# Three sparse sums over graph edges: dense tiles of edges with a list of pairs, and a deeper gather buffer

## What was changed

Edges are sorted without padding into 416 tiles, so a tile can hold edges of several blocks. A list of 440 pairs (tile, block) is built in the sort; a sum gathers each tile once and runs one one-hot, matmul and add for each pair. The one-hot compares the record's whole target number less 128 times the block. The gather takes its row numbers straight from the records, into a ring of 32 tiles; SyncE passes on the landings in order through one semaphore. ScalarE and TensorE read tile, block and buffer of the pairs into registers, four pairs at a time. Sums without a count use 256 columns instead of 258, and unweighted one-hots have no multiplication. In the sort TensorE places 200 columns of records instead of 192, and GpSimd sends the other 216.

```diff
-ET = -(-((EDGES + NB * (P - 1)) // P) // UN) * UN
+PAIRS = EC + NB - 1
+DEEP = 32
+GB = 16
-BYPE = 192
+BYPE = 200
...
 def segment_sum(...)
+            WIDE = AW if counted else D
...
+                def load(eng, row, pair, n, lo, hi):
+                    _, vals = nc.values_load_multi_w_load_instructions(
+                        m[row, ds(pair, n)], engines=(eng,), min_val=lo, max_val=hi)
+                    return vals
...
 sync
+                    def relay(first, last):
...
+                        with sp.Fori(max(first, 1), last) as t:
+                            for b in range(GB):
+                                sp.wait_ge(s_g[b], t * 16 + 16)
+                                sp.sem_inc(s_done, 1)
...
 gpsimd
-                            if b % 4 == 0:
-                                pool.wait_ge(s_fld, t * 2 + (b // 4 + 1))
-                            at_least(pool, s_seg, (t - 1) * UN + (b + 1))
-                            pool.nop(nofuse=True)
-                            pool.indirect_dma_start(G[:, b, 0:D], None, table[:, :],
-                                                    bass.IndirectOffsetOnAxis(idx[:, b // 4, b % 4:b % 4 + 1], 0))\
-                                .then_inc(s_g[b], 16)
+                    for t in range(EC):
+                        if t % (GB // 2) == 0:
+                            at_least(pool, s_done, t - GB // 2)
+                        at_least(pool, s_seg, t - DEEP + NB)
+                        a = t % DEEP * AW
+                        pool.indirect_dma_start(G[:, a:a + D], None, table[:, :],
+                                                bass.IndirectOffsetOnAxis(recs[:, t + 1, 0:1].bitcast(i32), 0))\
+                            .then_inc(s_g[t % GB], 16)
...
 vector
+                        dve.wait_ge(s_wl, t * UN + (b + 1))
...
-                        a = acc[:, ds(blk * AW, AW)]
-                        dve.tensor_tensor(a, a, banks[b][:, 0:AW], ALU.add).then_inc(s_acc, 1)
+                        a = acc[:, ds(at, WIDE)]
+                        dve.tensor_tensor(a, a, banks[b][:, 0:WIDE], ALU.add).then_inc(s_acc, 1)
...
 scalar
-                            r = recs[:, ds(t * UN + 4 * h, 4), :]
-                            act.copy(idx[:, h, :], r[:, :, 0].bitcast(i32)).then_inc(s_fld, 1)
-                            at_least(act, s_hot, (t - 1) * UN + (4 * h + 4))
-                            act.copy(wl[:, 4 * h:4 * h + 4, :], r[:, :, 1:3]).then_inc(s_wl, 1)
+                            tile = load(mybir.EngineType.Activation, GATHERS, t * UN + 4 * h, 4, 1, EC)
+                            blk = load(mybir.EngineType.Activation, BLOCK, t * UN + 4 * h, 4, 0, NB)
+                            for j in range(4):
+                                b = 4 * h + j
+                                at_least(act, s_hot, (t - 1) * UN + (b + 1))
+                                r = recs[:, ds(tile[j], 1), :].rearrange("p a f -> p (a f)")
+                                if which == 0:
+                                    act.copy(wl[:, b, 0:1], r[:, 1:2])
+                                act.activation(wl[:, b, 1:2], r[:, 2:3], ACT.Identity,
+                                               bias=minus[:, ds(blk[j], 1)]).then_inc(s_wl, 1)
...
 tensor
-                            pe.wait_ge(s_g[b], t * 16 + 16)
+                            tile = load(mybir.EngineType.PE, GATHERS, t * UN + 4 * h, 4, 1, EC)
+                            at = load(mybir.EngineType.PE, DEEP_AT, t * UN + 4 * h, 4, 0, (DEEP - 1) * AW)
+                            for j in range(4):
+                                b = 4 * h + j
+                                pe.wait_ge(s_hot, t * UN + (b + 1))
+                                at_least(pe, s_acc, (t - 1) * UN + (b + 1))
+                                pe.wait_ge(s_done, tile[j])
+                                pe.matmul(banks[b][:, 0:WIDE], hot[:, b, :], G[:, ds(at[j], WIDE)],
+                                          start=True, stop=True)\
+                                    .then_inc(s_seg, 1)
```

## The computation

```python
edge_index = jnp.stack([src, dst])            # 53125 edges, 3125 nodes, 256 features
x = x + _L0_gnn_ref(_layernorm(x), src, dst, edge_weight, W, b)   # segment_sum(w * x[dst], src), then a linear layer
x = x + _L0_ffn_ref(_layernorm(x)[None], ...)[0]                  # mixture of 8 experts, 2 per token
x = x + _L1_gnn_ref(_layernorm(x), edge_index, ...)               # two SAGE layers:
#   agg = segment_sum(x[src], dst); cnt = segment_sum(1, dst); agg / max(cnt, 1) @ Wl.T + bl + x @ Wr.T
x = x + _L1_ffn_ref(_layernorm(x)[None], ...)[0]                  # mixture of 16 experts, 2 per token, with a layer norm
```

## Where the time went without the edit

| | |
|---|---|
| time, median of 3 runs | 3526.41 us (3525.89 to 3528.32) |
| the profiled execution, its own time | 3528.89 us |
| its span in the trace | 3527.1 us |
| PE busy | 2726.8 us, 77% |
| GpSimd (POOL) busy | 2145.9 us, 61% |
| DVE busy | 1754.1 us, 50% |
| ACT busy | 528.2 us, 15% |
| gathers of the three sums | 1320, starting between 400.1 and 3028.3 us |

### Profiler output for the unedited kernel

The page is one execution under the profiler, slowest core; times in us unless marked ns, Lnnn a source line. Parts: engine busy times, 40 slices in busy tenths (PEclk is TensorE's granted clock), DMA queues, the critical chain, the costliest instruction groups (busy, mean ns, idle before and its releaser), DMA issues. The chain is left out here.

```text
span 3527.1 us, 49553 instructions
## 1 busy us (share of the span) xinstructions
PE 2726.8 (77%) x7754; PEld 1487.7 (42%) x7755; DVE 1754.1 (50%) x4727; ACT 528.2 (15%) x1914; POOL 2145.9 (61%) x2210
## 2 busy tenths in 40 slices
PE   2999788787875999980587787799798887569980
PEld 1444333333364666650233333344333333346650
DVE  8678455555453222214455555432555555543338
ACT  1444100000030222220000000011000000102220
POOL 3777577777676777775577777400677777214430
PEclk9999755666566999995566657699556657559995
DMA  2100133334412111112434443300333334321113
GB/s 66 39 2 2 58 127 125 128 125 138 107 44 75 34 33 34 33 27 75 153 116 129 128 128 116 80 16 18 104 104 105 104 104 129 61 102 63 62 56 108
DMA packets 136908, 287.68 MB, mean 82 GB/s; under 512 B 48929, under 2 KB 79243, under 8 KB 133398
## 3 DMA queue, kind: packets, MB, share of 16 engines
q0 software_dynamic: 95072, 205.14, 20.8%
q1 hardware_dynamic: 35062, 75.17, 5.9%
q10 hardware_dynamic: 6720, 6.77, 0.6%
HBM read 248.34 MB, written 38.58 MB: 81 GB/s over the span
## 5 line engine op out<-in xcount | busy, mean ns | idle before, releaser
L663 PE MATMUL bank<-seg_table_G,seg_table_hot 128*128 128x258 f32 x2640 | 1370.3, 634 | 473.8 <-DMA seg_table_G<-table,seg_table_idx 363.4
L573 POOL DMA_INDIRECT seg_table_G<-table,seg_table_idx x1320 | 1252.8, 949 | 697.3 <-issue 329.9
L663 PEld LDWEIGHTS bank<-seg_table_G,seg_table_hot 128*128 128x128 f32 x2640 | 614.7, 282 | 1229.2 <-DVE wbuf L612 627.9
L605 DVE TENSOR_SCALAR seg_table_hot<-iota_row,seg_table_wl 128x128 f32<-128x128 f32 x1320 | 486.7, 369 | 498.6 <-PE bank L663 347.2
L612 DVE TENSOR_TENSOR wbuf<-wbuf,bank 128x258 f32 x1320 | 559.3, 424 | 280.5 <-PE bank L663 271.1
L193 POOL DMA_INDIRECT records<-rec,pos_dst x416 | 405.5, 975 | 126.8 <-issue 126.8
L999 PE MATMUL bank<-wbuf,ff_hT 128*128 x1408 | 326.4, 381 | 8.0 <-ACT ff_hT L1032 3.5
L343 PE MATMUL bank<-wbuf 128*128 128x440 f32 x768 | 292.8, 543 | 48.9 <-ACT wbuf L317 48.9
L981 PE MATMUL bank<-wbuf,ff_xT 128*128 x704 | 327.9, 601 | 2.4 <-DVE ff_xT L1045 1.5
L193 POOL DMA_INDIRECT records<-wbuf x224 | 254.6, 1137 | 115.5 <-issue 69.2
L648 ACT COPY seg_table_idx<-seg_table_recs 128x4 int32 (+1 forms) x330 | 64.9, 197 | 1591.3 <-DMA seg_table_G<-table,seg_table_idx 1526.8
(11 more groups left out here) (216 smaller groups left out, 1745.9 us busy)
## 6 DMA issues: line engine op xcount, KB each, us to landing
seg_table_G<-table,seg_table_idx POOLq DMA_INDIRECT x1320, 2.7
wbuf<-in_m_w SPq DMA_DIRECT2D x8, 2048.0 KB, 8.7
wbuf<-in_m_w SPq DMA_DIRECT2D x16, 1024.0 KB, 13.8
slots_y<-ff_y SPq DMA_DIRECT2D x56, 128.0 KB, 1.7
records<-rec,pos_dst POOLq DMA_INDIRECT x416, 2.1
table<-wbuf SPq DMA_DIRECT2D x2, 3200.0 KB, 10.9
tokens_x<-wbuf ACTq DMA_DIRECT2D x10, 640.0 KB, 3.3
cb_Y<-tokens_y SPq DMA_DIRECT2D x5, 1280.0 KB, 6.0
```

Source lines behind the costliest of these rows:

```text
L573: pool.indirect_dma_start(G[:, b, 0:D], None, table[:, :], bass.IndirectOffsetOnAxis(idx[:, b // 4, b % 4:b % 4 + 1], 0))\
L605: dve.tensor_scalar(hot[:, b, :], iota_row[:, 0:P], wl[:, b, 1:2], wl[:, b, 0:1], ALU.is_equal, ALU.mult).then_inc(s_hot, 1)
L663: pe.matmul(banks[b][:, 0:AW], hot[:, b, :], G[:, b, :], start=True, stop=True)\
```

## Expected

GpSimd's gathers were taken to pace the three sums, about 550 us each, with other engines close behind. Fewer gathers save 90 us, of which 66 stay; the sort adds 12, together 78: 3448 us, range 3405 to 3600.

## Timing with the edit

Run time went up by 0.62%.

The changed kernel takes 3548.49 us (median of 4 runs, 3547.20 to 3549.14) beside 3526.15 us for the kernel before in the same rounds: ratio 1.0062, 95% interval 1.0044 to 1.0079. The profiled span is 3545.4 us.

The account below looks back on a forecast made before the run.

Parts of the forecast that it names:

- the hidden case: In the sums, TensorE's register reads stay hidden behind queued matmuls and cost nothing: 3448 us, taken as likeliest; faster 0.68.
- the way to the other side: In the sums, TensorE's unhidden reads make a pair 1.15 + 0.65 us: about 4150 us, half hidden near 3750; slower 0.28.
- The gathers: In each sum, 24 fewer GpSimd gathers save 30 us, 90 in all; some 8 us a sum return, 66 stay.
- The sort: In the sort, 8 records move from GpSimd, said to end that stage, to TensorE: 12 us saved.
- the start: The deep buffer and gathers no longer waiting for a ScalarE copy should only help the start; no size given.

## Looking back

### Why the prediction was wrong

**The main cause.** The change made TensorE's sequencer the pace of the sums. For every four pairs it reads eight values into registers, 3.3 us in which it hands over no matmul, and with the handing over of the pairs and the loop's branch that makes 5.0 to 5.4 us, 1.29 us a pair or 568 us for 440 pairs. From 450 to 900 us this sequencer never stood still for more than 0.11 us. With half of these reads taken off TensorE the kernel took 3411.53 us, with none (and without the loop) 3397.62 us, and with half as many again 4199.4 us, where the kernel before took 3526.15 and the changed one 3548.49.

**The step that failed** is the choice of the hidden case: the forecast took TensorE's reads to be hidden behind queued matmuls, and counted nothing for them. That the reads could cost had been named as the way to the other side. The matmuls do run on while the sequencer reads: it handed over four pairs in some 1.3 us while the array took up to 3.78 us for them, and it was reading the next values meanwhile. But a stream that overlaps with the array has a length of its own. The comparison to make was 3.3 us of reads, 1.7 of handing over and 0.2 for the loop's branch, 5.2 us for four pairs, against the 4.7 us in which GpSimd gathers for four pairs (416 gathers at 1.25 us for 440 pairs), and the first is the larger. That 3548 us lies inside the forecast's range of 3405 to 3600 us is luck: none of its cases leads there, as the hidden case gave 3448 us and the others 3750 and 4150. The Trainium skill's page "Perfetto Trace Analysis", section "Sequencer Loop", says that a sequencer pushes engine instructions into a queue and starts executing control instructions itself. The trace agrees: at 938.84 us the reads start 0.12 us after the fourth pair was handed over, while the array works on its pairs until 941.3.

**The price of the other side was wrong too.** It added the reads to the array's 1.15 us a pair and came to 4150 us, or 3750 if half was hidden. (Its own terms, 790 us a sum where it had counted 550 for the kernel before, give some 4230, and 3810 for half.) The two streams overlap, so a pair costs the longer of the two, 1.29 us and not 1.80. That is why the loss is only 22 us. The price of a read was nearer: 0.32 us a value was taken from VectorE's idle time, and TensorE's sequencer spends 0.41 (1.63 us for four).

**The gathers** were forecast to give 90 us, of which 8 us a sum would go back because three engines run at nearly one pace. Where TensorE does not hold them up this was too low: with half the reads the three sums span 1585.4 us instead of 1688.0, 102.6 us less, and in sum 3 the gathers start one every 1.25 us. Nothing went back, and stalls of the kernel before (in sum 1 its gathers take 560.9 us where 550 would do) went as well. In the changed kernel itself all of it was held behind TensorE: gather t waits until t-7 pairs are done, so GpSimd ran at TensorE's pace, 154 gathers in 200 us where the kernel with half the reads has 160, and at the end of each sum 37.4 to 38.5 us of pairs were left over.

**The sort** was forecast to give 12 us, because GpSimd's records end that stage. The first gather came 10.5 us earlier (389.6 instead of 400.1 us), but most of that by another path, so the nearness of the two numbers is luck. GpSimd did end the sort of the kernel before. Its last record starts at 375.35 us and has landed at 377.7, and the DRAIN with which its sequencer closes the stage lasts until 387.1; VectorE, the last of the others, is through at 384.16:

```profile
L97 POOLq DRAIN  x1: 9214/9214/9214, 377.9 to 377.9; - x1
...
L97 DVEq DRAIN  x1: 17/17/17, 384.1 to 384.1; - x1
```

In the kernel after, GpSimd's last record starts 23 us earlier, at 352.2 us, and its DRAIN is over at 363.2. Now VectorE ends the stage, behind TensorE's last matmul:

```profile
L99 POOLq DRAIN  x1: 8558/8558/8558, 354.6 to 354.6; - x1
...
L99 DVEq DRAIN  x1: 17/17/17, 382.8 to 382.8; - x1
```

So the forecast had the right engine, but only 3.0 of its 23 us count, because TensorE and VectorE take almost as long as before: TensorE's last matmul of the sort starts at 382.0 us instead of 383.3, which gives 1.3 more. The stage ends 4.3 us earlier, and so does the DMA of the records behind it. The rest of the gain, 6.15 us, lies between this DMA and the first gather. The timeline of the kernel before:

```profile
387.98 0.33 SPq L561 DMA_DIRECT2D seg_table_recs<-records  x1
389.39 5.43 DVE L583 MEMSET wbuf<- 128x6450 f32 x1 [10.74 <-issue]
...
394.88 0.62 DVE L593 CAST seg_table_hot<-bank 128x440 int32<-128x440 f32 x1
...
400.08 1.03 POOL L573 DMA_INDIRECT seg_table_G<-table,seg_table_idx  x1 [23.56 <-ACT seg_table_idx L648]
```

and of the kernel after:

```profile
383.67 0.36 SPq L619 DMA_DIRECT2D wbuf<-records  x1
387.55 0.59 DVE L648 CAST seg_table_hot<-bank 128x416 int32<-128x416 f32 x1 [9.92 <-DMA wbuf<-records]
...
389.62 1.04 POOL L631 DMA_INDIRECT seg_table_G<-table,wbuf  x1 [36.30 <-DVEq L651]
...
392.75 5.65 DVE L656 MEMSET wbuf<- 128x6708 f32 x1 [1.58 <-issue]
```

From the CAST to the first gather it is 2.07 us instead of 5.20, as the gather waits for three steps of VectorE and no longer for six and a ScalarE copy; that is 3.1 us. The forecast had said that the start would gain without that copy, and counted nothing for it. The records have landed at 392.95 us before and at 387.52 after. Before, the accumulator's MEMSET held the CAST for 1.9 us more; after, it stands behind the gather. The remaining 1.1 us is the DMA itself, which has landed after 3.85 us instead of 4.97, with three fields a record instead of four.

**What held.** The pairs stay at 440, and matmuls, one-hots and adds with them; a gather keeps its 0.948 us and its 0.30 us of issue; and where TensorE reads less, GpSimd is the pace at 1.25 us a gather.

### What to carry to other kernels

Count an engine's sequencer as a resource of its own: reads of values, address arithmetic, bounds, waits against registers and branches stand in one line with the handing over of work, and no busy share shows them. Where an engine starts its groups at even distances, whatever the granted clock makes of their length, it is not the array that sets the pace; gaps in the sequencer's entries then tell whether the sequencer waits for another engine (176 us of 450 with half the reads) or is itself the pace (no gap over 0.11 us). Put data-dependent reads on an engine with time to spare: ScalarE read the tile numbers all along, and letting it wait for the landing took 137 us off with three changed lines.

### What the hardware showed beside

- The same read of four values is a TENSOR_LOAD of 331 ns on TensorE's sequencer, 344 on VectorE's and 484 on ScalarE's, but the arithmetic and bounds behind it are the larger part: 1.3 of 1.63 us on TensorE.
- A releaser is the semaphore that came last, and not always the cause. The changed kernel's page puts 430.5 us of TensorE's idle time to SyncE's relay, which passes on the landings. With the relay and TensorE's waits for it left in place and only the reads and the loop taken away, the kernel became 151 us faster.
- The granted clock did not set the pace of the changed sums. It was 0.61 in 480 to 960 us of the kernel before, and 0.71 to 0.78 in 450 to 900 us after, where TensorE was busy 57% of the time; four pairs took 1.99 us in one group and 3.59 in the next, and their starts stayed 5.0 to 5.4 us apart.
- The DRAIN with which GpSimd's sequencer closes the sort lasted 9.2 us in the kernel before, though the last record had landed 0.2 us before it began, and the other engines waited 3.0 us for its end. What it waits for is open.
